# Ten products that nobody reads, on TensorE in the first ten steps of a state-space scan

**Profile.** The page is one execution under the profiler, slowest core; times in us unless marked ns, Lnnn a source line. Parts: engine busy times, 40 slices in busy tenths (PEclk is TensorE's granted clock), DMA queues, the critical chain, the costliest instruction groups (busy, mean ns, idle before and its releaser), DMA issues.

```text
span 466.9 us, 4336 instructions; the slowest of 8 cores (455.0 to 466.9 us)
## 1 busy us (share of the span) xinstructions
PE 375.2 (80%) x1409; PEld 182.9 (39%) x1409; DVE 362.3 (78%) x429; ACT 201.0 (43%) x280; POOL 166.6 (36%) x112
## 2 busy tenths in 40 slices
PE   2527999998788879987948997596838799979896
PEld 2104445432336633666312332121214645433643
DVE  3766746687948655569799788997999999997595
ACT  2464844789451144655232677644216312120200
POOL 0210001102210000027270565755437777990183
PEclk9999967999859979975785997955866799989999
DMA  6970340004000000698372646966637973300430
GB/s 148 205 169 0 79 93 0 0 2 122 0 1 1 1 1 0 171 216 225 100 179 77 148 121 172 242 154 160 167 78 178 239 183 101 91 0 0 136 100 34
DMA packets 17281, 47.80 MB, mean 102 GB/s; under 512 B 4861, under 2 KB 6555, under 8 KB 17039
## 3 DMA queue, kind: packets, MB, share of 16 engines
q1 hardware_dynamic: 17259, 47.53, 41.3%
HBM read 31.73 MB, written 2.62 MB: 74 GB/s over the span
## 4 chain that ended last, share of the span: by engine, by line
PE 27%; DVE 21%; issue 5%; ACT 5%; DMA 4%; POOL 2%; SPq 0%; DVEq 0%; POOLq 0%; ACTq 0%
DVE delta_rows L2076 9%; DVE late L1361 5%; PE spare L1632 5%; PE ysum L1613 4%; PE delta_rows L1820 3%; PE spare L1799 3%; PE ysum L1603 2%; DVE late L1429 2%; DMA late<-du_scratch 2%; PE spare L1662 2%; ACT delta_rows L1959 1%; POOL late L1413 1%; DMA du_scratch<-early 1%; PE ysum L1799 1%; PE delta_rows L151 1%
## 5 line engine op out<-in xcount | busy, mean ns | idle before, releaser
L1413 POOL TENSOR_TENSOR late<-late,early 128x1024 f32<-128x1024 f32 x45 | 94.5, 2116 | 109.0 <-PE ysum L1613 57.6
L2076 DVE TENSOR_TENSOR_SCAN delta_rows<-delta_rows,late 128x1024 f32<-128x1024 f32 x42 | 96.1, 2289 | 14.4 <-ACT delta_rows L1959 8.8
L1959 ACT ACTIVATE delta_rows<-delta_rows,w_nega 128x1024 f32<-128x1024 f32 x48 | 51.9, 1087 | 109.6 <-PE delta_rows L1820 109.5
L1820 PE MATMUL delta_rows<-dstk,w_sel 96*128 96x512 f32 x96 | 48.3, 593 | 31.9 <-DVE late L1429 25.6
L1429 DVE TENSOR_TENSOR late<-delta_rows,early 128x1024 f32<-128x1024 f32 x41 | 50.2, 1223 | 1.3
L1820 PEld LDWEIGHTS delta_rows<-dstk,w_sel 96*128 96x128 f32 x96 | 19.6, 239 | 60.9 <-DVE late L1429 34.7
L1613 PE MATMUL ysum<-late,w_ysel 128*32 128x512 f32 x180 | 36.5, 738 | 0.0
L929 PE MATMUL h<-early,late 128*96 128x512 f32 x48 | 29.1, 691 | 4.5 <-DVE late L591 4.5
L1799 PE MATMUL spare<-late,w_wconv 128*128 128x384 f32 x80 | 29.1, 508 | 3.1 <-DVE late L1361 3.1
L603 DVE SCALAR_TENSOR_TENSOR early<-early,late,h 96x512 f32<-96x512 f32 x24 | 17.7, 736 | 14.5 <-ACT early L818 14.2
L936 PE MATMUL h<-early,late 96*96 96x512 f32 x48 | 28.0, 668 | 0.3 <-DVE early L603 0.3
(11 more groups left out here) (250 smaller groups left out, 677.5 us busy)
## 6 DMA issues: line engine op xcount, KB each, us to landing
late<-du_scratch SPq DMA_DIRECT2D x48, 512.0 KB, 5.3
dstk<-early SPq DMA_DIRECT2D x16, 192.0 KB, 4.0
early<-late SPq DMA_DIRECT2D x21, 128.0 KB, 2.5
late<-late SPq DMA_DIRECT2D x4, 567.0 KB
early<-bc_scratch SPq DMA_DIRECT2D x4, 512.0 KB, 6.2
late<-late SPq DMA_DIRECT2D x4, 504.0 KB, 4.8
du_scratch<-early SPq DMA_DIRECT2D x4, 384.0 KB, 4.1
late<-late SPq DMA_DIRECT2D x2, 697.5 KB, 6.9
```

The source lines that it names most:

```text
L1413: engine.tensor_tensor(hs[q % 6][:], du[q % 3][:], bst[par][:], ALU.mult).then_inc(s_dbu[k].sem, 1)
L1820: mm = nc.tensor.matmul(pd[q % 2][:, half(h)], sel, dstk[j][:, half(h)], start=True, stop=True)
L1959: nc.scalar.activation(pd[q % 2][:], pd[q % 2][:], ACT.Exp, scale=env["nega"][:, c * NG + g:c * NG + g + 1]).then_inc(s_da.sem, 1)
L2076: nc.vector.tensor_tensor_scan(state(img, q)[:], pd[q % 2][:], hs[q % 6][:], 0.0, ALU.mult, ALU.add).then_inc(s_h.sem, 1)
```

**Timings so far.**

- time, median of 2 runs: 467.71 us (466.27 to 469.16)
- the profiled execution: 468.73 us, span of its slowest core 466.9 us
- spans of the eight cores: 455.0 to 466.9 us
- mean granted TensorE clock of the cores: 0.857 (the slowest) to 0.895
- PE (TensorE) busy: 375.2 us (80%)
- DVE (VectorE) busy: 362.3 us (78%)
- ACT (ScalarE) busy: 201.0 us (43%)
- POOL (GpSimd) busy: 166.6 us (36%)
- chain that ended last: PE 27%, DVE 21%, issue 5%, ACT 5%, DMA 4%

**Task.**

```python
x = x + _L0_conv_ref(_gn(x), ...)   # likelihood of a small per-channel MLP
x = x + _L1_conv_ref(_gn(x), ...)   # 55x55 convolution, kernel from an MLP, by FFT
x = x + _L2_conv_ref(_gn(x), ...)   # selective state-space scan, below
x = x + _L3_conv_ref(_gn(x), ...)   # 5x5 involution, 8 heads

# L2, per image: L = 1024 positions, 192 inner channels, 16 states
xc = conv_general_dilated(xt_pad, conv_w, ...) + conv_b   # 4 taps
x_conv = silu(xc)
dt, B_ssm, C_ssm = split(einsum('bdl,kd->blk', x_conv, W_x), ...)
delta = softplus(dt @ W_dt.T + b_dt + b_dt)
def step(h, inp):
    u_t, d_t, B_t, C_t = inp
    dA = exp(d_t[..., None] * A)
    h = dA * h + (d_t * u_t)[..., None] * B_t[:, None, :]
    return (h, einsum('bdn,bn->bd', h, C_t))
y = scan(step) + D * x_conv
out = einsum('bdl,cd->bcl', y * silu(z_gate), W_out)
```

**Change tried.** In steps 0 to 4 and 6 to 8 of the first scan TensorE gets one more product at the end of the step, and in step 9 two. Each multiplies the first 32 columns of an identity (96 rows) with 512 columns of the convolution's weights, and writes rows 96 to 127 of the first ysum bank. Nothing waits for them and they wait for nothing.

```diff
+BUSY_AT = {0: 1, 1: 1, 2: 1, 3: 1, 4: 1, 6: 1, 7: 1, 8: 1, 9: 2}
...
                         if q in CONV_BACK:
                             back(use, CONV_BACK[q])
                     skip(q, 1)
+                    for n in range(BUSY_AT.get(q, 0) if b == 0 else 0):
+
+                        nc.tensor.matmul(py[DC:128, 0:HALF], env["eye128"][0:C, 0:32], env["wconv"][0:C].rearrange("p k d -> p (k d)")[:, 0:HALF],
+                                         start=True, stop=True)
```

**Forecast.** VectorE and TensorE were taken to set the first scan's pace in turns. A clock gain of 2 to 3 us less 0.5 to 1 us lost made about 1.7 us faster: 466.0 us, range 461.5 to 470.0.

**After the run.** Slower: a run takes 1.3% more time than it did.

The kernel with the ten products takes 475.61 us against 469.28 us for the kernel before, measured side by side: ratio 1.0132, 95% interval [1.0076, 1.0188]. The profiled execution took 475.17 us, its slowest core, core 5, 473.4 us. The eight cores span 461.7 to 473.4 us (455.0 to 466.9 before), and each of them is later than it was before. Their mean granted clock is 0.863 to 0.885.

The account below looks back on a forecast made before the run.

Parts of the forecast that it names:

- The size of a product: Each added 96x512 product takes about 0.84 us at half clock, 0.46 us at full; 5 to 8 us of TensorE work.
- The row that it took for half clock: Chain row of eight convolution products, 6.73 us, against 3.65 us for eight of the same kind at full clock.
- Most falls where TensorE waits for VectorE, 0.5 to 1 us lost: Over the ten steps, most added work falls in TensorE's waits; a few products that don't fit lose 0.5 to 1 us.
- The gap ahead of delta 9: The product behind the group norm's sums goes into a 0.59 us gap and pushes the next delta by about 0.3 us.
- The gain from the clock: Full clock before the skip products and eight convolution products shortens the chain by up to 4.6 us, less VectorE's share.
- an earlier return of the full clock at the convolution: At the eight convolution products, the second place, the full clock returns earlier; likeliest gain, worth about 2 us.
- VectorE for busy 5.00 of 5 us: VectorE, busy 5.00 of 5 us where the clock would help, gives back part of the up to 4.6 us.
- The other side: Clock unchanged, every added product at half clock pushes a delta, ten times about 0.3 us: 471 us; no separate chance given.
- inside 2%: Whole kernel: change within 2% at chance 0.93, faster 0.04, slower 0.03; 2% is 9.4 us.
- the clock would not be held throughout: First scan: added work under 1 us in steps of 4 to 5 us, and the gap before the sums stays empty.

**Why the prediction was wrong.**

**The measured outcome and its cause.** The kernel became 1.3% slower because a product keeps TensorE for 1.85 us at the half clock, the ten for 17.0 us on the slowest core, and though nothing waits for its result, the next delta starts only behind it. Those of steps 0 to 2 stand where TensorE had almost no idle time, and they alone set the first scan back by 4.7 us in the mean of the eight cores. With the products cut to one instruction of 0.61 us each, in the same places and as wide, the kernel took 0.9975 of the time before [0.9919, 1.0031]: the loss went with their length.

**The size of a product: the term that failed.** The prediction took one product for about 0.84 us at half clock and 0.46 us at full, 5 to 8 us in all. It divided the time of a chain row by its count, 6.73 us by 8. But the count is of instructions, and a product of float32 operands, as these are, is two of them. The row that it took for half clock had part of its time at full: eight instructions of 0.92 us would make 7.4 us. Measured in the chain of core 3 (L1870 is the added product), a product takes 1.85 us at half clock and 0.97 us at full:

```profile
217.15 1.85 PE ysum L1870 x2
...
227.83 0.97 PE ysum L1870 x2
```

With 16-bit operands of the same 512 columns the added product is one instruction that takes 0.54 us from its start to that of the next, 3.4 times less than 1.85 us. The Trainium skill, "FP8 and Floating Point Precision", TensorE Precision Notes, says that a true FP32 product makes four passes through the array. An estimate by that page would be a factor of 4; the traces show 3.4.

**"Most falls where TensorE waits for VectorE, 0.5 to 1 us lost": wrong for the first three products.** What a product costs is its length less the idle time ahead of the next delta (the two products with which TensorE opens a step). On core 3 that idle time was 0.29 us ahead of delta 2 (counted from 0), none ahead of delta 3, 1.82 us ahead of delta 4 and 2.09 us ahead of delta 5. These deltas started at 199.33, 202.79, 208.32 and 214.14 us, and after the change at 202.41, 207.91, 213.42 and 218.93 us: 3.1, 5.1, 5.1 and 4.8 us later. So the products of steps 0 and 1 cost 3.1 us, that of step 2 another 2.0 us, and those of steps 3 and 4 nothing, as forecast. The means over eight cores agree: 2.9, 4.7, 4.6 and 4.6 us later, counted from the end of the forward transform. With the products of steps 0 to 4 alone the kernel took 1.0108 [1.0036, 1.0181] times the time before, and its steps 0 to 4 were as long as with all ten (28.7 us, 24.0 before).

**The gap ahead of delta 9.** It was forecast that the product behind the group norm's sums doesn't fit its gap of 0.59 us and pushes the next delta by 0.3 us. On core 3 it pushed it by 1.2 us, near 1.85 less 0.59: the delta came 5.35 us later, 241.13 against 235.78 us, of which 4.2 us had already been lost when the sums began (236.24 against 232.07 us). The two products of step 9 added another 1.2 us up to the start of the convolution (6.6 us late). With the five products of steps 6 to 9 alone the trace shows 3.0 us more in steps 5 to 9, the mean of the cores over the executions 1.4 us more, and the timed ratio was 0.9993 [0.9940, 1.0046]; how much of this part reaches the slowest core is open.

**The gain from the clock: it didn't come.** The prediction took an earlier return of the full clock at the convolution, worth 2 us, for the likeliest. (It took VectorE for busy 5.00 of 5 us where the clock would help; that holds at the convolution, and at the skip products it was 3.85 us.) With TensorE busy all of 200 to 220 us (core 3) the clock stayed at 0.50, 1.2 GHz, as it had with 16.09 of 20 us busy before. Two of these stretches, first before and then after the change (TensorE's busy time is the first figure behind the 5.00 of the length, the clock the third from the end):

```profile
205.00:210.00 5.00, 3.17 (x17) 2.74 (x17) 4.97 (x3) 1.51 (x3) 4.54 (x3) 0.50 1.01 295
210.00:215.00 5.00, 2.91 (x15) 2.62 (x15) 4.96 (x4) 1.25 (x2) 0.00 (x0) 0.50 0.84 207
```

```profile
205.00:210.00 5.00, 5.00 (x20) 2.98 (x18) 4.05 (x3) 2.22 (x3) 5.00 (x3) 0.50 1.02 284
210.00:215.00 5.00, 5.00 (x19) 2.98 (x19) 4.96 (x3) 0.58 (x2) 0.59 (x1) 0.50 0.84 191
```

The convolution's first eight instructions took 5.53 us, and 5.39 us before; over the eight cores 5.8 us in the mean, and 6.0 us before. Even with twenty products, two for each one, the clock stayed at 0.50 through steps 1 to 4, TensorE busy all the time. In that kernel the eight convolution instructions then took 3.60 us on every core. On four cores the clock had fallen after a wait of 4.04 to 4.10 us at the group norm's sums and came back during eight added instructions in a row (6.75 us); on the other four, where that wait was 2.34 us, it had never fallen. In the mean these additions cost 5.0 us in steps 5 to 9 to gain 2.4 us. So the gain at the convolution that the prediction hoped for exists, and ten products didn't bring it.

The Trainium skill, "TensorE: Matmul & The Clock Gate", Part 1, says that activity releases the throttle, and gives TensorE's busy-ness as what is watched. The traces agree only in part: a wait of 4.04 us or more was followed by the half clock, but no gap at all for 20 us did not bring the full clock back. What set apart the work behind which it came back was not separated.

**The other side was named, with too low a price.** The way to a slower kernel, the clock unchanged and every product pushing a delta by 0.3 us, is near to what happened. It was priced at 471 us, 3.3 us above the time before; the medians measured side by side lie 6.3 us apart. Not every product pushed a delta, but on core 3 that of step 2 alone pushed one by 2.0 us.

**What held.** The prediction placed the change inside 2%, and it is: 1.3%. That the clock would not be held throughout was right too. Behind step 9 the traces differ by only 0.6 us in sum, the changed kernel being the shorter, so the loss arises in the steps that hold the products.

**What to carry to other kernels.**

Find out what one product is in instructions before dividing a row of a chain by its count: here a product of float32 operands is two (1.85 us at half clock), and one of float32r or 16-bit operands is one (0.58 and 0.54 us), though the profile prints f32 for the first two alike. Work added to an idle engine is free only up to the idle time of each single step, at the clock of that stretch: here 0.29 us, none, 1.82 and 2.09 us in four steps in a row, against 1.85 us. An average over the steps hides that.

Filling gaps to win back TensorE's clock is a trade. The ten products of steps 0 to 4 in the kernel with twenty cost 13 us and moved no clock there. The ten of steps 6 to 9 cost 1.7 us and returned 2.4 us on the four cores where the clock stayed up, and cost 8.3 us on the others. No run has those of steps 6 to 9 alone in that number, so whether they would pay by themselves is not shown.

**What the runs showed of the hardware.**

- TensorE with no gap in 20 us stayed at the half clock (19 to 20 instructions in 5 us: in each step the delta, sixteen 64-column instructions and the two of the added product). With twice the added products, whose instructions and the delta's make 4.7 us of 512-column work in a row in each step, it stayed as well. During eight added instructions in a row, after a delta, the full clock came back.
- With twenty products TensorE waited 2.34 us at the group norm's second sum on four cores and the clock stayed full; on the other four it waited 4.04 to 4.10 us and the clock was at half behind it. Steps 5 to 9 took 26.8 and 33.5 us. The wait alone does not decide: with ten products it was 2.36 to 2.37 us on seven cores, but 1.4 to 1.5 us of waiting stood ahead of the first sum too, where twenty left none, and the clock was at half behind it on all of them.
- An instruction of VectorE on 96x1 values took 0.22 us on some cores and 1.85 to 2.04 us on others, of the same kernel in the same execution. It came up in kernels with and without the added products; its cause is open.
- Part of the drift between the cores of one run goes with the moment at which the clock returns. Behind the skip products the twelve sums take 1.92 us on cores 3, 4 and 7 of the changed kernel (spans 461.7 to 461.9 us) and 3.63 us on cores 0, 2, 5 and 6 (spans 465.4 to 473.4 us). Cores 6 and 7 reached the stage together (191.03 and 191.06 us) and end 3.7 us apart. With the products of steps 6 to 9 alone, where nothing is added ahead of these sums, four cores show 3.63 us too, so the added work need not be what delays the clock.
